# GNN stack on one core: output scatters held to the tiles' pace, second layer-norm turn moved to tile 12

### Which function is being tuned?

```python
h = jnp.maximum(_layernorm(x, axis=-1), 0.0)
x = x + _L2_gnn_ref(h, L2_gnn_weight, ..., src, dst, edge_type_86)
h = jnp.maximum(_layernorm(x, axis=-1), 0.0)
x = x + _L3_gnn_ref(h, src, dst)
...
# inside _L2_gnn_ref
x = h[src]
y = h[dst]
c = w_comp[etype]
xb = jnp.einsum('ei,bio->ebo', x, weight)
msg = jnp.einsum('eb,ebo->eo', c, xb)
x_hat = x @ A1_w.T + A1_b
y_hat = y @ A2_w.T + A2_b + rel_emb[etype]
a = jnp.tanh(jax.nn.relu(jnp.sum(x_hat * y_hat, axis=-1) / scale))
...
nei = jax.ops.segment_sum(a[:, None] * msg, dst, num_segments=N)
...
h_new = jnp.where((in_deg > 0)[:, None], nei + curr, jnp.zeros_like(nei))
return jax.nn.relu(h_new)
```

### What does the change do?

Layer-norm turn two comes after three turns of the tile loop (12 tiles) and no longer after 24 (96 tiles). Before every third of the 284 scatters POOL waits for two more finished tiles. The two parts are cut as before, at column 100.

```diff
-L2_TURNS = ((0, 24), (24, EC // 4))
+L2_TURNS = ((0, 3), (3, EC // 4))
...
             pool.wait_ge(s["dense_out"], 16 * (DCHUNKS + 1))
-            scatter(out, lambda k: x4c[:, k, :], outSc, N - 1, s["outsc_out"], GW1)
-            scatter(out, lambda k: x4c2[:, k, :], outSc2, N - 1, s["outsc_out"], W2)
-            scatter(out, lambda k: OUT[:, k, :], icols["outS"], N - 1, s["outs_scattered"])
+            def beside_tiles(source, idx, sm, n, before):
+                for k in range(n):
+                    if (before + k) % 3 == 0:
+                        pool.wait_ge(s["l2_done"], 2 + 2 * (before + k) // 3)
+                    scatter(out, source, idx, N - 1, sm, 1, k)
+
+            beside_tiles(lambda k: x4c[:, k, :], outSc, s["outsc_out"], GW1, 0)
+            beside_tiles(lambda k: x4c2[:, k, :], outSc2, s["outsc_out"], W2, GW1)
+            beside_tiles(lambda k: OUT[:, k, :], icols["outS"], s["outs_scattered"], EC, GW1 + W2)
```

### Where does the old version spend its time?

How to read it: one execution, slowest core, us unless ns; L and a number is a source line. 1 busy time by engine, 2 the same in 40 slices (tenths; PEclk the granted TensorE clock), 3 DMA queues, 4 the chain that set the end, 5 groups by cost and what they waited for, 6 DMA issues and landing times.

```text
span 3565.3 us, 15751 instructions
## 1 busy us (share of the span) xinstructions
PE 381.4 (11%) x1643; PEld 140.5 (4%) x1643; DVE 1942.2 (54%) x3685; ACT 280.0 (8%) x1132; POOL 2549.6 (72%) x2240
## 2 busy tenths in 40 slices
PE   0000000000000000000000277377400000000000
PEld 0000000000000000000000022122100000000000
DVE  8999899700894231169984578878881300001000
ACT  0000011000000000011110133133200000000000
POOL 7778878877068556778877777877257477777775
DMA  1010121111030011122210000000020001121111
GB/s 18 16 24 14 53 60 54 24 13 13 2 120 7 6 30 16 7 65 54 54 39 3 3 4 6 4 7 7 2 84 9 29 10 12 13 13 17 12 12 5
DMA packets 82826, 83.83 MB, mean 24 GB/s; under 512 B 47244, under 2 KB 74648, under 8 KB 81480
## 3 DMA queue, kind: packets, MB, share of 16 engines
q0 software_dynamic: 70912, 26.24, 8.7%
q1 hardware_dynamic: 5992, 31.44, 2.2%
q10 hardware_dynamic: 5856, 25.60, 1.9%
HBM read 40.72 MB, written 53.51 MB: 26 GB/s over the span
## 4 chain that ended last, share of the span: by engine, by line
POOL 57%; issue 21%; DVE 12%; PE 6%; DMA 1%; POOLq 1%; ACT 1%; DVEq 0%; ACTq 0%
POOL mf L425 18%; POOL xd L425 9%; POOL out L431 8%; POOL xs L425 8%; POOL z L425 7%; POOL pay L425 6%; POOL x_rows L431 3%; DVE z L1276 2%; PE ps L1607 2%; DVE z L554 1%; PE ps L1608 1%; POOLq L425 1%; DVE mf L554 1%; PE ps L1597 1%; DVE z L947 1%
## 5 line engine op out<-in xcount | busy, mean ns | idle before, releaser
L1061 DVE TENSOR_TENSOR_SCAN z<-nsrc,z 128x24 f32<-128x24 f32 x320 | 36.6, 196 | 648.7 <-DMA z<-l_third_rows,nsrc 648.7
L425 POOL DMA_INDIRECT mf<-l_own_rows,lists x124 | 199.5, 1609 | 236.1 <-DMA l_own_rows<-pay 198.9
L425 POOL DMA_INDIRECT xs<-in_x,i_src x196 | 276.6, 1411 | 62.7 <-issue 62.7
L425 POOL DMA_INDIRECT z<-l_third_rows,nsrc x240 | 240.2, 1001 | 86.8 <-issue 73.6
L425 POOL DMA_INDIRECT mf<-x_rows,i_srcX x196 | 250.4, 1277 | 67.2 <-issue 67.2
L425 POOL DMA_INDIRECT pay<-payload_by_dst,i_rank x196 | 217.9, 1111 | 62.7 <-issue 62.7
L425 POOL DMA_INDIRECT xd<-x_rows,i_dstX x196 | 219.9, 1122 | 59.7 <-issue 59.7
L431 POOL DMA_INDIRECT out<-outs,i_outS x196 | 214.1, 1092 | 62.4 <-issue 62.4
L425 POOL DMA_INDIRECT xd<-in_x,i_dst x196 | 208.9, 1066 | 65.6 <-issue 65.6
L431 POOL DMA_INDIRECT out<-outs,i_outD x196 | 196.2, 1001 | 59.7 <-issue 59.7
L1276 DVE TENSOR_REDUCE z<-pay 128x512 f32 x196 | 192.7, 1003 | 0.0
(11 more groups left out here) (417 smaller groups left out, 2643.8 us busy)
## 6 DMA issues: line engine op xcount, KB each, us to landing
z<-in_x ACTq DMA_DIRECT2D x20, 624.0 KB, 5.2
out<-z ACTq DMA_DIRECT2D x20, 624.0 KB, 3.0
l_own_rows<-pay SPq DMA_DIRECT2D x2, 3626.0 KB, 10.0
l_first_rows<-mf SPq DMA_DIRECT2D x2, 3234.0 KB, 9.3
l_third_rows<-z SPq DMA_DIRECT2D x10, 384.0 KB, 2.3
z<-l_third_rows,nsrc POOLq DMA_INDIRECT x240, 3.2
payload_by_dst<-z SPq DMA_DIRECT2D x1, 3234.0 KB, 9.2
x_rows<-z SPq DMA_DIRECT2D x1, 3234.0 KB, 10.7
```

What stands on the lines that cost most here:

```text
L425: G.indirect_dma_start(out=dest(k), out_offset=None, in_=table, in_offset=bass.IndirectOffsetOnAxis(ap=idx[:, k:k + 1], axis=0), bounds_ch ...
L1061: chain.many([V.tensor_tensor_scan(z[:, :, f], cont, m[:, :, f], 0.0, ALU.mult, ALU.add) for f in range(D)])
```

### How long did it take before?

| what | value |
|---|---|
| profiled execution | 3567.03 us |
| its span | 3565.3 us |
| POOL busy | 2549.6 us (72%) |
| DVE busy | 1942.2 us (54%) |
| PE busy | 381.4 us (11%) |
| chain that ended last, by engine | POOL 57%, issue 21%, DVE 12%, PE 6% |
| scatters from `outs`, L431 | x196, 1092 ns each |
| last step of a tile on DVE, L1276 | x196, 1003 ns each |

### What did the forecast say?

The prediction took DVE's tile loop as the bound: a wait of some 66 us, the destination half ending at 2167, then 184 tiles to about 2612, 65 us later. It passed on +63 us: 3631 us, range 3618 to 3640.

### Did it help?

The kernel now needs 1.9% more time.

The changed kernel takes 3636.94 us, the median of eight runs, against 3568.62 us for the kernel before in eight runs beside it: 68.3 us slower, ratio 1.0193 (95% interval 1.0182 to 1.0204).

A forecast was written before the change was run, and what follows sets the result against it.

The forecast's parts named there:

- The turn comes before its data.: Second layer-norm turn: source half ends at 2077 us, destination gathers land at 2143, so DVE waits some 66 us.
- The source half, now beside the gathers, pushes their end back by 8 us or so.: POOL's gathers of part 1: a layer-norm turn beside them slows POOL, moving their end 8 us or so to about 2141.
- Holding the scatters back saves nothing.: Scatters in the tile loop: they end 25 us before the tiles, off the path, so pacing them saves nothing there.
- It costs nothing either.: Paced scatters: no cost, as the last wait asks for 188 tiles of 196 and they still end before the loop.
- the sum: Tile loop after the turn: from 2167 us, 184 tiles at 2.42 us each, ending at about 2612 us.
- Nearly all of the 65 us is passed on, +63 us.: After the tile loop: the last tile ends 65 us later, all that follows hangs on it, so +63 us.
- strongest way to be wrong: Tile loop: unhurried scatters shorten each tile by 0.35 us, giving back 64 us, ending at 3568 us; no separate chance given.

### Why was the prediction right, and where it was short?

The prediction was 3631 us, 63 us above before, in a range of 3618 to 3640 us; the kernel took 3636.94 us, 68.3 us above before.

The main cause of the 68.3 us is one wait: DVE stands still for 66.05 us in the second layer-norm turn. That turn normalizes the source rows of columns 100 to 195 and then their destination rows. The source half now ends at 2075.4 us, but POOL ends the 96 gathers that the destination half needs only at about 2140 us, and all later tiles come that much later. With the turn moved alone and the scatters unpaced, DVE waited 66.09 us and the kernel was 66.4 us slower than before. With the turn at tile 32 the wait was 17.9 us and the kernel 17.8 us slower. With 95 of the 96 gathers left out, the turn at tile 12 and the scatters paced, there was no wait and the kernel was 2.5 us slower, which is not clear of the noise. With the scatters paced alone it was 0.7 us slower, no difference that the runs can tell. The time follows the wait in all of them.

- *The turn comes before its data.* Right. The prediction put the source half's end at 2077 us, the gathers' landing at 2143, and the wait at some 66 us; the trace has 2075.4, 2141.5 and 66.05.
- *The source half, now beside the gathers, pushes their end back by 8 us or so.* Right in kind, short in size: four gathers take 14.4 us together where four others take 4.0, so 10.4 us, and counted from the loop's start the last gather ends 10.2 us later than before. That the landing still came at 2141.5 us, before the 2143 us forecast, and the wait within 0.05 us of the 66 is in part luck: the loop started 2.4 us earlier in the execution after, and the landing took 1.4 us where 2 us were allowed. Had the gathers run undisturbed, the wait would have been about 56 us, an estimate from these 10.4 us.
- *Holding the scatters back saves nothing.* Right. They were not on the path: before, the last ended 25 us ahead of the last tile, and after, 16 us.
- *It costs nothing either.* This step was off, by a small amount. The 184 tiles behind the turn took 448.5 us with paced scatters and 444.5 us with free ones; the sum had 445 us, since it took 2.42 us a tile from a stretch with free scatters. Over the loop DVE's waits for ACT's copies of the tiles' products grew from 99.6 to 110.9 us while its own work shrank by 7.3 us; why is not shown. With the wait taken away the paced tiles took 448.4 us, and this and all other extras left the kernel 2.5 us slower; with the turn at tile 96, where POOL rarely waits for the tiles, 0.7 us.
- *Nearly all of the 65 us is passed on, +63 us.* The 2 us taken off had no row behind them. All of it was passed on: from the scores of the last tiles to the end of the span it is 1018.2 us before and 1017.5 us after, so next to nothing was absorbed there.

The forecast of +63 us was thus 5.3 us under the measured 68.3 us: 2 us taken off without a reason, and some 3 us by which the 184 tiles were slower than the sum had them. The split is approximate, since the profiled execution, 3633.46 us, lies 3.5 us under the median. Direction, cause and size came from setting the start of the moved work beside the end of what it waits for, both read from the timelines before.

The prediction's strongest way to be wrong was that a slower pace makes each tile 0.35 us shorter and brings the time back to 3568 us. It did not come about: paced tiles were slower, not faster.

### What carries over to other kernels?

When work is moved earlier, set its new start beside the time at which its inputs land, by the timeline before; the gap is the price, and it goes nearly one to one into the end when all that follows hangs on that engine, as here, where waits of 66.1 and 17.9 us made the kernel 66.4 and 17.8 us slower. A stage split in two parts hides the second part's loads only while enough tiles of the first part stand between them: here the gathers landed 122 us after the loop's start and the source half fills 24 us of that, so some 40 tiles of 2.4 us had to stand before the turn, by estimate, and 12 were left. The 17.9 us of wait that remained with 32 tiles are some 7 tiles, which agrees. Slowing transfers that end ahead of the path saves nothing, and making the path's engine and the transfer's queue step together can cost a little.

### What did the runs show of the hardware?

A gather of 1.0 us on POOL took 3.1 to 4.0 us when it was issued beside certain DVE instructions of the layer-norm turn, and 1.0 us beside others. The timeline of DVE in the changed kernel, in the stretch of the first two long gathers:

```profile
2051.41 3.34 DVE L581 TENSOR_REDUCE st<-mf 128x96 f32<-128x3072 f32 x1
...
2055.03 3.36 DVE L560 TENSOR_TENSOR z<-mf,st 128x3072 f32<-128x3072 f32 x1
2058.43 3.36 DVE L560 TENSOR_TENSOR mf<-z 128x3072 f32<-128x3072 f32 x1
2061.82 3.35 DVE L585 TENSOR_REDUCE st<-mf 128x96 f32<-128x3072 f32 x1
```

The gather issued at 2055.76 ended at 2059.26, 0.87 us after the first TENSOR_TENSOR; the one issued at 2059.57 ended at 2062.66, 0.87 us after the second. The ones at 2054.46 and 2062.96, whose starts lie beside a TENSOR_REDUCE, took 0.99 and 1.00 us. In the tiles, whose TENSOR_TENSOR reads `ps`, scatters took 0.98 to 1.03 us. It is the same in the kernel before, where scatters beside the turn are long:

```profile
2260.94 3.36 DVE L554 TENSOR_TENSOR z<-mf,st 128x3072 f32<-128x3072 f32 x1
2261.59 3.56 POOL L431 DMA_INDIRECT out<-outs,i_outS  x1 [0.30 <-issue]
```

The Trainium skill, "SBUF — State Buffer", section "Who interferes with whom", says that VectorE and GpSimd share a port pair under an exclusive lock, that a VectorE instruction with two inputs in SBUF contends with a GpSimd instruction that reads SBUF, and that `tensor_reduce` on this chip never contends. The trace agrees: 3.50 and 3.09 us beside a TENSOR_TENSOR with both inputs in SBUF, 1.0 us beside the reduce, and 0.98 us in the tiles, whose TENSOR_TENSOR has one input, `ps`, in PSUM. That the SBUF read in question is the gather's column of indices is argued, not shown. The same section counts `tensor_tensor` among the operations that did not stall a GpSimd-issued DMA in its probe; the two gathers of 3.50 and 3.09 us each began beside a TENSOR_TENSOR and ended 0.87 us after it, so for these indirect gathers the measurement decides: it does stall them.
